# A feed-forward product by Strassen's seven block products, in two passes over k, with transposing DMAs

## The chip, the cores and the metric

The kernel runs on one core of one Trainium2 chip. The metric is the device time of one execution in microseconds (us). "Before" is the kernel as it stood, "after" the changed one.

## The reference, cut to what matters

`x` is (16, 256, 2048), `ctx` is (16, 256, 512), `W` is (2048, 2048), all float32. The change touches only the second of two steps: a layer norm of each row of x1, and a product of the 4096 rows with W and a low-rank addition to W.

```python
def ffn(x, lora_A, lora_B, W, bias, lora_weights):
    h = einsum('bsd,nrd->nbsr', x, lora_A)
    lora_out = einsum('nbsr,nor->bso', h, lora_B * coef)
    return einsum('bsd,od->bso', x, W) + bias + lora_out
x = x + tanh(g_xattn) * xattn(layernorm(x), ctx, ...)
x = x + tanh(g_ffn) * ffn(layernorm(x), ...)
```

## The kernel before, in words

The program is two blocks of hand-written engine streams, one after the other. The first block is the cross-attention over 16 batches. It stores x1 (x plus attention) in DRAM by `store_x1`, and its last stretch loads the first blocks of W. Its matrices of probabilities are turned by transposing DMAs (`turn_p`, L269). The change leaves this block alone but for small additions.

The second block is the feed-forward. Every float32 operand is split into two float16 parts, high and low, and a product is three matmuls: high by high, high by low, low by high (L1119, L1120, L1121).

**Weights.** W arrives in 16 blocks of 1 MB (`load_w_block`, L114). `unit` (TensorE) turns a 512 x 128 piece of W with four transposing matmuls (L1095) into one PSUM bank and adds the low-rank part with one float32 matmul (L1098). ScalarE rounds the bank to its high part (`w_high`, L966), VectorE makes the low part (`w_low`, L1044). There are 64 units, then the whole of W stays in SBUF as `wh` and `wl`.

**Rows.** There are 32 row tiles of 128 rows by 2048 columns. Of each tile SP loads x1 into one of four slots of `xring` (L898), VectorE takes statistics (L994), GpSimd the inverse deviation (L949) and the tile plus bias (L952), VectorE normalises (L1012) and turns 32 x 32 squares (L1024), 16 small DMAs spread the squares (L908), ScalarE makes the high parts (L973) and VectorE the low ones (L1029). TensorE then runs `product` for four column blocks of 512, 16 k tiles by three matmuls each, so 192 matmuls of 128 x 512 a tile and 6144 in all. VectorE scales each bank and adds it to `xring` (`finish`, L1038); SP stores the tile (L940; the last one by L936 in four parts). The operands of a tile are made while the tile before it is multiplied.

## Time and profile before

| | us |
|---|---|
| median of 3 runs | 2397.74 |
| lowest, highest | 2396.88, 2398.97 |
| the profiled execution | 2396.64 |
| its span in the trace | 2394.9 |
| first matmul of the row products starts | 1065.07 |
| last one starts | 2390.93 |

A row of the trace gives start, duration, engine, line, operation and operands; in brackets stands how long the engine was idle before, and what ended that. PE is TensorE, PEld its weight loads, DVE VectorE, ACT ScalarE, POOL GpSimd, SPq the queue of DMAs that SyncE issues.

### The profile page before, as it was taken

Reading aid. Unit: us, or ns where it says so; the run is one execution under the profiler, and the core shown is the slowest. Engines: PE = TensorE matmul, PEld = TensorE weight load, DVE = VectorE, ACT = ScalarE, POOL = GpSimd, SP = SyncE. Lnnn points to the kernel's source line nnn. Section 1 sums busy time; section 2 is a strip of 40 time slices with the busy share of each in tenths; the row PEclk is TensorE's granted clock in tenths of the full one; section 3 lists DMA queues with packets and bytes.
Section 4 is the critical chain, followed back from the end, with each engine's and each line's share of the span. In section 5 each row is a group of like instructions: output and inputs, shape, how many; then the busy total and the mean of one; then the engine's idle time right before and its main releaser. Section 6 shows DMA issues by size and latency. Waiting matters only on the chain.

```text
span 2394.9 us, 28578 instructions
## 1 busy us (share of the span) xinstructions
PE 2342.1 (98%) x10976; PEld 1090.9 (46%) x10976; DVE 1162.9 (49%) x2300; ACT 765.5 (32%) x1365; POOL 344.3 (14%) x251
## 2 busy tenths in 40 slices
PE   4999999999999999899999999999999999999999
PEld 2444444444444444454444444444444444444444
DVE  4777777777777677472322323232322323232320
ACT  3777777677776675340000000000000000000000
POOL 1112111211112112010110101010110101010110
PEclk7999999999999999999999999999999999999999
DMA  4777877777777956652221313122221313122210
GB/s 131 168 169 183 177 176 179 175 184 177 173 168 172 197 132 185 197 176 66 82 77 64 95 53 103 54 95 62 81 77 64 93 53 104 54 95 62 71 53 36
DMA packets 371213, 282.31 MB, mean 118 GB/s; under 512 B 295728, under 2 KB 296752, under 8 KB 362800
## 3 DMA queue, kind: packets, MB, share of 16 engines
q1 hardware_dynamic: 366512, 264.31, 42.0%
q10 hardware_dynamic: 4608, 16.78, 2.8%
q8 instruction: 56, 0.92, 0.2%
q14 instruction: 37, 0.30, 0.0%
HBM read 113.25 MB, written 67.11 MB: 75 GB/s over the span
## 4 chain that ended last, share of the span: by engine, by line
PE 58%; DVE 0%; SPq 0%; DMA 0%; issue 0%; ACT 0%; POOL 0%
PE ps_f L1119 18%; PE ps_f L1120 18%; PE ps_f L1121 18%; PE ps_w L1098 2%; PE ps_w L1095 1%; SPq L908 0%; DVE stats L994 0%; DVE wl L1044 0%; DMA u<-u2t 0%; DVE u L1012 0%; DVE u2t L1024 0%; DVE xring L1038 0%; DVE u2t L1029 0%; ACT wh L966 0%; ACT u2t L973 0%
## 5 line engine op out<-in xcount | busy, mean ns | idle before, releaser
L1119 PE MATMUL ps_f<-wh,u2t 128*128 128x512 f16 x2048 | 776.2, 379 | 2.0 <-DVE u2t L1029 2.0
L1121 PE MATMUL ps_f<-wh,u2t 128*128 128x512 f16 x2048 | 776.2, 379 | 0.0
L1120 PE MATMUL ps_f<-wl,u2t 128*128 128x512 f16 x2048 | 776.2, 379 | 0.0
L973 ACT ACTIVATE u2t<-u 128x512 f16<-128x512 f32 x128 | 70.3, 618 | 1196.7 <-DMA u<-u2t 1196.7
L1038 DVE SCALAR_TENSOR_TENSOR xring<-ps_f,a_ffn,xring 128x512 f32<-128x512 f32 x128 | 96.0, 750 | 669.1 <-PE ps_f L1121 668.3
L720 PE MATMUL ps_s<-pt,vh 128*128 128x512 f16 x1024 | 307.6, 382 | 9.3 <-issue 7.4
L1119 PEld LDWEIGHTS ps_f<-wh,u2t 128*128 128x128 f16 x2048 | 200.4, 98 | 244.4 <-issue 2.8
L1121 PEld LDWEIGHTS ps_f<-wh,u2t 128*128 128x128 f16 x2048 | 200.4, 98 | 241.6
L1120 PEld LDWEIGHTS ps_f<-wl,u2t 128*128 128x128 f16 x2048 | 200.4, 98 | 241.5
L430 ACT ACTIVATE pf<-ps_e,nbias,e_scale 128x512 f32<-128x512 f32 x256 | 199.0, 777 | 191.9 <-DVE nbias L574 191.9
L349 POOL TENSOR_TENSOR ul<-u,uh 128x512 f16<-128x512 f32 x128 | 154.9, 1213 | 641.1 <-ACT uh L411 553.5
L566 DVE TENSOR_REDUCE nmax<-ps_e 128x1 f32<-128x512 f32 x256 | 175.6, 686 | 92.3 <-PE ps_e L720 92.2
L591 DVE SCALAR_TENSOR_TENSOR pn<-pf,rinv,pn 128x512 f16<-128x512 f32 x256 | 180.9, 748 | 64.6 <-ACT pn L440 63.3
L1029 DVE TENSOR_TENSOR u2t<-u,u2t 128x512 f16<-128x512 f32 x128 | 82.4, 685 | 255.6 <-ACT u2t L973 255.6
L720 PE MATMUL ps_e<-gh,uh 128*128 128x512 f16 x512 | 194.9, 381 | 4.9 <-POOL ul L349 4.9
L720 PE MATMUL ps_s<-pt,vl 128*128 128x512 f16 x512 | 195.7, 382 | 0.0
L720 PE MATMUL ps_e<-gl,uh 128*128 128x512 f16 x512 | 194.8, 381 | 0.0
L720 PE MATMUL ps_e<-gh,ul 128*128 128x512 f16 x512 | 194.8, 380 | 0.0
L440 ACT ACTIVATE pn<-pf,rinv 128x512 f16<-128x512 f32 x256 | 170.8, 714 | 59.3 <-DVE rinv L585 48.8
L949 POOL TENSOR_TENSOR rstd<-vare,minus_half 128x1 f32<-128x1 f32 x32 | 17.6, 551 | 1151.6 <-DVE vare L1002 1151.6
L720 PE MATMUL ps_s<-uh,wsk 128*128 128x512 f16 x512 | 173.2, 379 | 0.6 <-DVE xb L600 0.6
L720 PEld LDWEIGHTS ps_s<-pt,vh 128*128 128x128 f16 x1024 | 100.5, 98 | 132.7 <-issue 14.0
(113 smaller groups left out, 1999.9 us busy)
## 6 DMA issues: line engine op xcount, KB each, us to landing
xb<-in_x SPq DMA_DIRECT2D x64, 512.0 KB, 5.3
x_scratch<-xb SPq DMA_DIRECT2D x64, 512.0 KB, 4.3
xring<-x_scratch SPq DMA_DIRECT2D x32, 1024.0 KB, 5.3
u<-u2t SPq DMA_DIRECT2D x512, 64.0 KB, 2.0
out<-xring SPq DMA_DIRECT2D x31, 1024.0 KB, 3.9
wscan<-in_L_ffn_W ACTq DMA_DIRECT2D x32, 512.0 KB, 4.2
xring<-in_L_ffn_W SPq DMA_DIRECT2D x12, 1024.0 KB, 5.2
ctxr<-in_ctx SPq DMA_DIRECT2D x16, 512.0 KB, 4.7
```

What stands on the lines that cost most here:

```text
L349: nc.gpsimd.tensor_tensor(ul[:, ct, cols], u32[:, ct, :], uh[:, ct, cols], ALU.subtract).then_inc(s_ul, 1)
L430: nc.scalar.activation(pf[:, i, :], ps_e[g % 2][:, t, :], ACT.Exp, bias=nbias[:, i:i + 1], scale=e_scale[:, b % 2:b % 2 + 1], accum_out=rs ...
L440: nc.scalar.activation(pn[:, i, 0, :], pf[:, i, :], ACT.Copy, scale=rinv[:, i:i + 1]).then_inc(s_pnh, 1)
L566: nc.vector.tensor_reduce(nmax[:, i:i + 1], ps_e[g % 2][:, t, :], AX.X, ALU.max, negate=True).then_inc(s_nmax, 1)
L591: nc.vector.scalar_tensor_tensor(out=pn[:, i, 1, :], in0=pf[:, i, :], scalar=rinv[:, i:i + 1], in1=pn[:, i, 0, :], op0=ALU.mult, op1=ALU.s ...
L720: ins = nc.tensor.matmul(dst, lhs, rhs, start=first and n == 0, stop=last and n == len(ops) - 1)
L973: nc.scalar.activation(split_part(r, 0, k), rows_part(k), ACT.Copy).then_inc(s_u2h, 1)
L1029: nc.vector.tensor_tensor(split_part(r, 1, k), rows_part(k), split_part(r, 0, k), ALU.subtract).then_inc(s_u2l, 1)
L1038: nc.vector.scalar_tensor_tensor(out=o, in0=ps_f[oc][:, :], scalar=a_ffn[:, 0:1], in1=o, op0=ALU.mult, op1=ALU.add).then_inc(s_out, 1)
L1119: nc.tensor.matmul(ps_f[oc][:, :], hi, wh[:, n, :], start=kt == 0, stop=False)
L1120: nc.tensor.matmul(ps_f[oc][:, :], hi, wl[:, n, :], start=False, stop=False)
L1121: ins = nc.tensor.matmul(ps_f[oc][:, :], lo, wh[:, n, :], start=False, stop=kt == KT - 1)
```

## The change

The 16 batches give two row tiles each. The two tiles of a batch are the two block rows, two pieces of 512 of k the two block columns, and the two halves of 1024 output columns the other block index. A **job** is one batch over one half of k (1024): its four by four blocks are multiplied with seven block products instead of eight (Winograd's form of Strassen's algorithm). There are 32 jobs: **pass 1** (k 0 to 1023, jobs 0 to 15) and **pass 2** (jobs 16 to 31). Pass 1 stores x1 plus its partial result to a new scratch tensor in DRAM (`acc_scratch`), pass 2 loads that and stores the output.

A block product i has 4 k tiles, three matmuls each, and two column halves h: 12 matmuls for each pair (i, h). There are 14 pairs a job, k = 2i + h, 168 matmuls a job and 5376 in all.

Before each pass 8 **quads** are made (16 in all): four units of W (the same matmuls as before) into four banks, and from them seven weight operands, three read from a bank (`b_high`, `b_low`) and four sums and differences (`t_make`, `t_high`, `t_low`), the latter's low parts on GpSimd. The quads use two sets of four banks in turn.

The operands of the rows: VectorE normalises the batch's half rows in place (`normalise`), GpSimd makes four sums and differences (`first_sums`, `second_sum`, `last_sum`), ScalarE and VectorE split seven operands (`u_high`, `u_low`), and four transposing DMAs (`turn`) bring them to k-major form, two of operands 0 to 3 (`turn_x`), two of 4 to 6 (`turn_y`). The stream transposes and the 512 small DMAs are gone.

The banks are emptied by: ScalarE starts the running sum with product 0 (`start_run`); VectorE adds products 2, 4 and 6 to the running sum `run`, and products 1, 3 (twice) and 5 straight to the result; GpSimd adds the running sum to the result four times (`add_run`) and in pass 2 the bias (`add_bias`). Banks a to d carry products 0 to 3, then a, b, c carry 4 to 6.

The exponents of the splits change (U2_EXP 8, W_EXP 12), the loops of the second block are unrolled, and the first block takes batch 0's statistics of x1 on its way (`sum_stats`, 8 more BN_STATS).

```diff
+            BANK = ("a", "b", "c", "d", "a", "b", "c")
+            CHAIN = {0: (0, 0), 2: (0, 1), 4: (1, 1), 6: (1, 0)}
+            DIRECT = {1: ((0, 0, 1),), 3: ((1, 1, -1), (0, 1, -1)), 5: ((0, 1, -1),)}
+            SLOT = (0, 1, 2, 3, 0, 1, 2)
+            SETS = (("a0", "a1", "b0", "b1"), ("c0", "c1", "d0", "d1"))
...
+                    def turn(job, ops, slots, los, done):
+                        sp.wait_ge(s_ulo, NP * job + los)
+                        if job >= 2:
+                            sp.wait_ge(s_prod, EV * (job - 1))
+                        sp.dma_start_transpose(
+                            out=uc[:, job % 2, ops, :, :, :].rearrange("p o h k n -> p (o h k) n"),
+                            in_=un[:, slots, :, :].rearrange("p o h c -> p (o h c)")).then_inc(s_ut[done], 16)
+                    def turn_x(job):
+                        turn(job, slice(0, 2), slice(0, 2), 2, 0)
+                        turn(job, slice(2, 4), slice(2, 4), 4, 1)
+                    def turn_y(job):
+                        turn(job, slice(6, 7), slice(2, 3), 6, 3)
+                        turn(job, slice(4, 6), slice(0, 2), 7, 2)
...
+                    for job in range(JOBS):
+                        if job == B:
+                            load_w_pair(sp, 5)
+                            sp.wait_ge(s_unit, 32 + 8)
+                            load_w_pair(sp, 6)
+                            sp.wait_ge(s_unit, 32 + 16)
+                            load_w_pair(sp, 7)
...
+                        if 0 < job < JOBS - 1:
+                            load_xh(job + 1)
+                        if job == B - 1:
+                            for r in range(CT):
+                                sp.wait_ge(s_stored[job % 2 ^ 1][r], 16 * (B // 2))
+                            load_w_pair(sp, 4)
+                        elif job + 1 < JOBS:
+                            for r in range(CT):
+                                load_acc(job + 1, r)
+                        if job + 1 < JOBS:
+                            turn_x(job + 1)
+                            store(job, 0)
+                            turn_y(job + 1)
+                            store(job, 1)
...
@@ GpSimd, pass 1 @@
+                    for job in range(B):
+                        add_run(job, 0)
+                        add_run(job, 2)
+                        if job + 1 < B:
+                            rstd2_of(job + 1)
...
+                        add_run(job, 4)
+                        if job + 1 < B:
+                            first_sums(job + 1)
+                            second_sum(job + 1)
+                            last_sum(job + 1)
+                        add_run(job, 6)
...
@@ ScalarE @@
+                    def w_quad(q):
+                        w_copy(q)
+                        b_high(q, 0, 1, 2)
+                        b_high(q, 5, 2, 3)
+                        t_high(q, 0)
+                        t_high(q, 1)
+                        b_high(q, 1, 3, 4)
+                        t_high(q, 2)
+                        t_high(q, 3)
...
@@ ScalarE, u_high @@
+                        if i in (4, 5):
+                            act.wait_ge(s_ut[0], 16 * (job + 1))
+                        elif i == 6:
+                            act.wait_ge(s_ut[1], 16 * (job + 1))
...
@@ VectorE @@
+                    def prepare(job, k):
+                        if job < B:
+                            if 4 <= k <= 7:
+                                row_stats(job, k // 2 - 2, (2 * (k % 2), 2 * (k % 2) + 1))
+                            if k == 8:
+                                row_aggregate(job)
+                        steps = (9, 10, 11, 12, 13) if job < B else (3, 4, 5, 7, 8)
+                        if k == steps[0]:
+                            normalise(job)
+                        for s, ops in zip(steps[1:], ((0, 1), (3, 2), (4, 6), (5,))):
+                            if k == s:
+                                for i in ops:
+                                    u_low(job, i)
...
+                            for k in range(EV):
+                                evict(job, k)
+                                if job + 1 < JOBS:
+                                    prepare(job + 1, k)
...
@@ TensorE @@
+                    def product(job, i, h):
+                        if h == 0 and i in (0, 2, 4, 6):
+                            pe.wait_ge(s_ut[i // 2], 16 * (job + 1))
...
+                        for k in range(HK):
+                            hi, lo = uc[:, job % 2, i, 0, k, :], uc[:, job % 2, i, 1, k, :]
+                            wh, wl = (wc[:, i, s, k, CH * h:CH * (h + 1)] for s in range(2))
+                            nc.tensor.matmul(bank[:, :], hi, wh, start=k == 0, stop=False)
+                            nc.tensor.matmul(bank[:, :], hi, wl, start=False, stop=False)
+                            ins = nc.tensor.matmul(bank[:, :], lo, wh, start=False, stop=k == HK - 1)
```

Two places in the order of the instructions. VectorE in the feed-forward, before, one row tile (xring is the result, u2 and u2t the row operands):

```order
L994 BN_STATS stats2<-xring 128x6 x4
L999 COPY idle_dve<-minus_half 128x1
L1000 BN_AGGR mv2<-stats2 128x2
L1002 TENSOR_SCALAR vare2<-mv2 128x1
L1012 TENSOR_SCALAR u2<-xring,mv2,rstd2 128x16x4x32
L1024 STREAM_TRANSPOSE u2t<-u2 128x1024 x2
L1038 SCALAR_TENSOR_TENSOR xring<-ps_f0,a_ffn,xring 128x512
L1029 TENSOR_TENSOR u2t<-u2,u2t 128x512 x2
L1038 SCALAR_TENSOR_TENSOR xring<-ps_f1,a_ffn,xring 128x512
L1029 TENSOR_TENSOR u2t<-u2,u2t 128x512 x2
```

VectorE after, the second half of a job of pass 1 (k = 8 to 13; run is the running sum, xr the result, u32n and st the float32 row operands, un their float16 parts):

```order
L1280 SCALAR_TENSOR_TENSOR run<-ps_a0,a_ffn,run 128x512
L1250 COPY idle_dve<-minus_half 128x1
L1252 BN_AGGR mv2<-stats2 128x2 x2
L1255 TENSOR_SCALAR vare2<-mv2 128x2
L1280 SCALAR_TENSOR_TENSOR run<-ps_a1,a_ffn,run 128x512
L1264 TENSOR_SCALAR u32n<-u32n,mv2,rstd2 128x1024 x2
L1294 SCALAR_TENSOR_TENSOR xr<-ps_b0,na_ffn,xr 128x512
L1269 TENSOR_TENSOR un<-u32n,un 128x512 x2
```

What moved: the normalising of the next job stands behind the bank of k = 9, and the first two split operands, which the next job's first product reads, behind the bank of k = 10; before, all of it stood ahead of the tile's first bank.

SP's queue before, one row tile (the spreads of the next tile, the store of this one, the load of a later one):

```order
L898 DMA xring<-x1_scratch 128x2048
L908 DMA u2<-u2t 32x512 x16
L940 DMA out_0<-xring 128x2048
```

SP's queue after, one job of pass 1 (u32n is the next job's half rows, xr the rows that take the result):

```order
L943 DMA u32n<-x1_scratch 128x2x1024
L950 DMA xr<-x1_scratch 128x2048 x2
L970 DMA_TRANSPOSE uc<-un 128x16x128 x2
L961 DMA acc_scratch<-xr 128x2048
L970 DMA_TRANSPOSE uc<-un 128x8x128
L970 DMA_TRANSPOSE uc<-un 128x16x128
L961 DMA acc_scratch<-xr 128x2048
```

What moved: four transposing DMAs stand between the loads and the stores of one job in the same queue, and the second store stands behind all four.

## Rows read from the trace of the kernel before

**Rows 1.** The page: the span.
```profile
span 2394.9 us, 28578 instructions
```
**Rows 2.** Windows: length, then busy time (instructions) by engine, granted clock, DMA share, GB/s.
```profile
1100.00:2380.00 1280.00, 1280.00 (x5932) 580.32 (x5931) 363.96 (x543) 65.68 (x120) 152.21 (x60) 1.00 0.23 74
```
**Rows 3.** Timeline, TensorE: the first and the last matmul of the row products.
```profile
1065.07 0.38 PE L1119 MATMUL ps_f<-wh,u2t 128*128 128x512 f16 x1 [2.03 <-DVE u2t L1029]
...
2390.93 0.38 PE L1121 MATMUL ps_f<-wh,u2t 128*128 128x512 f16 x1
```
**Rows 4.** Groups by shape, feed-forward: busy us, mean ns, idle before them.
```profile
L952 POOL TENSOR_TENSOR xring<-xring,biasg 128x2048 f32<-128x2048 f32 x32 | 144.8, 4525 | 47.3 <-DVE u L1012 47.3
L1038 DVE SCALAR_TENSOR_TENSOR xring<-ps_f,a_ffn,xring 128x512 f32<-128x512 f32 x128 | 96.0, 750 | 669.1 <-PE ps_f L1121 668.3
L1029 DVE TENSOR_TENSOR u2t<-u,u2t 128x512 f16<-128x512 f32 x128 | 82.4, 685 | 255.6 <-ACT u2t L973 255.6
L994 DVE BATCH_NORM_STATS2 stats<-xring 128x6 f32<-128x512 f32 x128 | 78.8, 677 | 0.0
...
L973 ACT ACTIVATE u2t<-u 128x512 f16<-128x512 f32 x128 | 70.3, 618 | 1196.7 <-DMA u<-u2t 1196.7
```
**Rows 5.** Timeline, the making of the weights: start, us, engine.
```profile
977.25 0.65 PE L1095 MATMUL ps_w<-ident,xring 128*128 128x128 f32 x4 [4.15 <-PEq L250]
...
979.41 1.06 PE L1095 MATMUL ps_w<-ident,xring 128*128 128x128 f32 x4
...
981.56 0.60 PE L1095 MATMUL ps_w<-ident,xring 128*128 128x128 f32 x4
...
981.86 0.69 ACT L966 ACTIVATE wh<-ps_w,fscale 128x512 f32 x1 [1.42 <-PE ps_w L1098]
...
982.71 0.75 DVE L1044 SCALAR_TENSOR_TENSOR wl<-ps_w,fscale,wh 128x512 f32 x1 [1.36 <-ACT wh L966]
982.86 0.60 PE L1095 MATMUL ps_w<-ident,xring 128*128 128x128 f32 x4
...
1054.05 2.71 DVE L1044 SCALAR_TENSOR_TENSOR wl<-ps_w,fscale,wh 128x512 f16<-128x512 f32 x4
```
**Rows 6.** The page's groups: GpSimd's low part, float16 out.
```profile
L349 POOL TENSOR_TENSOR ul<-u,uh 128x512 f16<-128x512 f32 x128 | 154.9, 1213 | 641.1 <-ACT uh L411 553.5
```
**Rows 7.** Windows at the change of blocks (the granted clock stands third from the end).
```profile
960.00:970.00 10.00, 8.12 (x39) 3.53 (x37) 4.54 (x12) 1.20 (x2) 0.00 (x0) 1.00 0.75 219
...
978.00:980.00 2.00, 2.00 (x5) 0.86 (x5) 0.00 (x0) 0.25 (x1) 0.00 (x0) 0.50 0.76 219
```
**Rows 8.** Timeline, GpSimd and VectorE: inverse deviation, then normalising.
```profile
1234.78 0.55 POOL L949 TENSOR_TENSOR rstd<-vare,minus_half 128x1 f32<-128x1 f32 x1 [34.91 <-DVE vare L1002]
...
1235.47 1.35 DVE L1012 TENSOR_SCALAR u<-xring,mv,rstd 128x2048 f32<-128x2048 f32 x1 [0.77 <-POOL rstd L949]
```
**Rows 9.** Timeline, the last transposing DMA, its source and its reader.
```profile
960.62 1.42 DVE L591 SCALAR_TENSOR_TENSOR pn<-pf,rinv,pn 128x512 f16<-128x512 f32 x2 [0.79 <-ACT pn L440]
...
962.06 1.80 SPq L269 DMA_TRANSPOSE pt<-pn  x1
...
966.47 0.59 PE L720 MATMUL ps_s<-pt,vh 128*128 128x512 f16 x2 [1.88 <-DMA pt<-pn]
```
**Rows 10.** All 128 transposing DMAs (L269), issue to landing.
```profile
DMA to landing us min/median/max: 4.2/4.4/14.1
```
**Rows 11.** The page's DMA issues: KB each, median us to landing.
```profile
xring<-x_scratch SPq DMA_DIRECT2D x32, 1024.0 KB, 5.3
...
out<-xring SPq DMA_DIRECT2D x31, 1024.0 KB, 3.9
```
**Rows 12.** Windows: the attention's steady stretch, and three row loads together.
```profile
60.00:560.00 500.00, 497.94 (x2406) 235.44 (x2405) 390.95 (x899) 356.81 (x644) 97.11 (x96) 1.00 0.76 175
...
1068.00:1070.00 2.00, 2.00 (x11) 0.88 (x9) 2.00 (x5) 0.00 (x0) 0.00 (x0) 1.00 1.03 422
```
**Rows 13.** Timeline, VectorE: the last bank's eviction.
```profile
2391.35 0.75 DVE L1038 SCALAR_TENSOR_TENSOR xring<-ps_f,a_ffn,xring 128x512 f32<-128x512 f32 x1 [9.61 <-PE ps_f L1121]
```

More of the change, by code:

```diff
@@ L38 @@
 U_EXP = 10
+U2_EXP = 8
 P_EXP = 14
@@ L870, in flamingo_kernel @@
[L870 to L891 removed]
+            NP = 7
@@ new lines, in add_run @@
+                    def add_run(job, i):
+                        r = CHAIN[i][0]
+                        for h in range(2):
+                            if i == 0:
+                                pool.wait_ge(s_run0, 2 * job + h + 1)
+                            else:
+                                pool.wait_ge(s_ev, ev_of(job, i, h))
+                            if h == 0:
+                                pool.wait_ge(s_acc_in[job % 2][r], 16 * (job // 2 + 1))
+                            if h == 0 and job >= B and i in (2, 6):
+                                pool.wait_ge(s_bias, 4 * (job - B) + {2: 1, 6: 2}[i])
+                            o = region(job, CHAIN[i], h)
+                            nc.gpsimd.tensor_tensor(o, o, run[:, h, :], ALU.add).then_inc(s_add, 1)
@@ L975, in emit, with w_copy @@
-                    def emit(i, f, r, first, last):
-                        if not last:
-                            u2_high(i + 1, r + 1, range(4))
-                    with act.Fori(0, OC - 1) as oc:
-                        for kt in range(KT):
-                            w_high(oc, kt)
-                    for kt in range(KT):
-                        w_high(OC - 1, kt)
-                        if kt in ROWS_AT:
-                            u2_high(0, 0, ROWS_AT[kt])
-                    row_tiles(emit, act)
+                    def w_copy(q):
+                        act.wait_ge(s_unit, 4 * q + 1)
+                        if q >= 2:
+                            act.wait_ge(s_tmp, 4 * (q - 2) + 2)
+                        nc.scalar.activation(tmp[:, 5 + q % 2, :], banks[SETS[q % 2][0]][:, :], ACT.Copy,
+                                             scale=fscale[:, 0:1]).then_inc(s_sb12, 1)
@@ new lines, in normalise @@
+                    def normalise(job):
+                        b = job % B
+                        dve.wait_ge(s_xh_in, 16 * (job + 1))
+                        dve.wait_ge(s_rstd2, b + 1)
+                        for r in range(CT):
+                            rows = u32n[:, r, :, :].rearrange("p i c -> p (i c)")
+                            nc.vector.tensor_scalar(rows, rows, mv2[:, b, r, 0:1], rstd2[:, b, r:r + 1],
+                                                    ALU.subtract, ALU.mult).then_inc(s_norm, 1)
@@ L1081, in _, with unit @@
                 @block.tensor
                 def _(pe):
[L1084 to L1093 removed]
+                    def unit(q, n):
+                        oi, ki = ((1, 0), (0, 0), (1, 1), (0, 1))[n]
+                        p, h, k = q // 8, q // HK % 2, q % HK
+                        bank = banks[SETS[q % 2][n]]
@@ L1125, in _ @@
-                    for kt in range(KT):
-                        unit(OC - 1, kt)
-                    def emit(i, f, r, first, last):
-                        for oc in range(OC):
-                            product(i, r, oc)
-                    row_tiles(emit, pe)
+                        o0 = 1024 * oi + CH * h
+                        nc.tensor.matmul(bank[:, :], a_half[:, CH * ki + P * k:CH * ki + P * (k + 1)],
+                                         bt[:, o0:o0 + CH], start=False, stop=True).then_inc(s_unit, 1)
```

632 lines of the change are left out of this document (383 added, 249 removed).

## The prediction

> **What bounds the kernel now.** I read the windows first. From 1100 to 2380 us TensorE is busy for all 1280 us at a granted clock of 1.00, VectorE for 364, ScalarE for 66, GpSimd for 152, and the DMA engines for 0.23 of the time [rows 2]. So the feed-forward is bound by TensorE's matmuls alone. The timeline gives their rate: 6144 matmuls start between 1065.07 and 2390.93, the last one counts as one more, and a step is 1326.07 / 6144 = 0.2158 us [rows 3]. The mean duration of a matmul in the profile is longer than that; matmuls overlap, and only the step counts. The making of the weights ahead of it (977.25 to about 1065) has a unit of TensorE work every 1.30 us at full clock (981.56 to 982.86), and VectorE and ScalarE follow with one operation each [rows 5].
>
> **The matmuls that go.** After: 5376 matmuls instead of 6144. 768 x 0.2158 = 165.7 us less. One job is 168 x 0.2158 = 36.26 us, one pass of 16 jobs 580.2 us, one pair (i, h) 2.59 us. This holds only if nothing else needs more than 36.26 us a job.
>
> **Engine loads of a job.** VectorE: 14 evictions at 0.75, 7 low parts at 0.69, 8 statistics at 0.68 and two normalisings of 1024 columns at 1.35 / 2 [rows 4, 8]: 10.5 + 4.8 + 5.4 + 1.4 = 22 us. ScalarE 9 operations of at most 0.69: 6 us. GpSimd adds 2048 float32 columns in 4.53, so 512 in 1.13 [rows 4]: 12 of them are 13.6 us, in pass 2 also four of 1024 columns, 9.1 us, sum 22.6 us. DMA: the window with three row loads in flight shows the engines full at 422 GB/s, 2.5 us a MB; a job moves 5 MB so, 12.5 us. The attention's stretch has a share of 0.76 at 175 GB/s [rows 12]; per batch (8 steps, some 53 us) it moves 5.5 MB plainly and 4 MB by transposing DMAs. 40 us of share less 14 us leaves 26 us for 4 MB: an estimate of 6.5 us a MB. A job transposes 1.75 MB: 11 us. Sum 24 of 36 us. So no engine is the bound by its sum; what is left is the order.
>
> **The order inside a job of pass 1.** Count from the job's start. Pair k ends 2.59(k+1) later, and an eviction starts 0.21 after that (2391.35 against the end of the stepping at 2391.14) [rows 3, 13]. VectorE evicts k = 8 from 23.5 to 24.3, aggregates until about 25.1, GpSimd gives the deviation (0.55, and 0.14 more to the normalising, rows 8) at 25.7. k = 9 is evicted from 26.1, and the normalising runs 26.8 to 28.2. k = 10 is evicted at 28.7, then the low parts of operands 0 and 1, ready at 30.8 (back to back VectorE starts an operation every 0.66: four in 2.71, rows 5). Now the first transposing DMA. The last one of the attention had its source ready at 962.04 and its reader started at 966.47, 4.4 us; all 128 took 4.2 to 14.1, median 4.4 [rows 9, 10]. That gives 35.2 against the 36.26 at which the next job's first matmul wants it: **hidden, with 1.1 us to spare**. The cover is the last two pairs.
>
> The second transposing DMA starts at about 33.3 (operand 2 waits for GpSimd's second sum, 31.7) and is down at 37.7; it is wanted at 36.3 + 10.4. Operand 6 waits for that landing, since it reuses the slot, and VectorE waits in order ahead of the eviction of k = 13, which so ends at 39.9, 3.6 us into the next job; its bank is wanted at 49. GpSimd's last addition ends at 41.1. SP has the third and fourth transposing DMA ahead of the second store, so the store goes out near 43 and lands near 47 to 49 (1 MB: 3.9, rows 11). Only then is the load of the second rows issued (5.3, rows 11), behind 2 MB of other loads: down near 56, 19.7 us into the job. VectorE's statistics of these rows stand at k = 6 and 7 (18.3 to 23.5). A wait of some 1 us there is made up by k = 9. So this **ring** (store, load, statistics, normalising, first transposing DMA) takes some 35 of the 36.26 us. It has little to spare; it is the weak place.
>
> **Pass 2** takes no statistics: normalising at k = 3, first transposing DMA issued by 15, all seven operands split by 25.6. More than 10 us to spare. GpSimd's additions of bias stand between those the banks wait for; the worst, product 3's second eviction, is late by about 1 us and no matmul waits. 580.2 us.
>
> **The weights, twice 8 quads.** TensorE needs 4 x 1.30 = 5.2 us a quad. VectorE has 7 operations, ScalarE 8, and they wait for each other: from the first `t_make` three VectorE operations (0.66 + 0.66 + 0.75 = 2.07), then ScalarE's `t_high` and `b_high` (1.2), VectorE's last `t_make` (0.75), ScalarE's last `t_high`, next `w_copy` and `b_high` (1.8), with handovers of 0.05 to 0.16 (ScalarE's end at 982.55 to VectorE's start at 982.71, rows 5): **6.3 us a quad**. GpSimd has 4 x 1.21 = 4.9 us [rows 6], under that. So TensorE is no longer the bound here.
>
> Pass 1: the first `t_make` can start where VectorE starts now, 982.7 [rows 5]. Seven quads more, 44.1; seven row operands are split in ScalarE's chain, 7 x 0.62 = 4.3; the third pair of W blocks is queued on SP behind two transposing DMAs, I take 1 us. The last quad's first operation is at 1032.1. The first product wants only the banks of the quad before, 1.2 us earlier: it starts at **1031**, against 1065.1 now.
>
> Between the passes, from the end T of job 15: quad 8 runs at once (first `t_make` T+3.6), quad 9 at T+9.9. The third pair of blocks reuses the space of job 15's result: eviction and addition T+2.2, store T+6.1, load of 2 MB. Nearest rows: 2 + 2 x 2.5 = 7 us from the full rate, 2 x 5.3 = 10.6 at most [rows 11, 12]. I take 9, because its pieces are shorter: T+15.3, then two units and the handover: `t_make` of quad 10 at T+19 instead of T+16.2. Five quads on it is T+50.5, and products start at **T+50** (45 to 56).
>
> **Start and end.** The attention block gets 8 statistics on VectorE, which is busy 391 of 500 us there while TensorE is busy 498 [rows 12]: nothing, at most 2 us. At the start of pass 1 the loads of jobs 0 and 1 crowd (5.5 MB at 2.5 is 14 us): I take 1 us. At the end: eviction T+0.2 to 1.0, GpSimd's addition 2.15, store of 1 MB 3.9: the span ends T+6.1; now it is 2394.9 - 2391.1 = 3.8 [rows 1, 3].
>
> **Sum**, against the profiled execution: 1031 + 580.2 + 1 + 50 + 580.2 + 6.1 = 2248.5 us of span. That execution took 2396.64 for a span of 2394.9, 1.7 more, and the median is 1.1 above it. 2248.5 + 1.7 + 1.1 = **2251 us**, a gain of 146: 166 from the matmuls and 34 from the earlier start, less 51 for the second making of the weights and 2 at the end.
>
> **Rivals.**
>
> *The ring of pass 1 is longer than a job.* For it: the 1.1 us and 1.3 us to spare above, transposing DMAs up to 14.1 us [rows 10], and four DMAs in SP's queue ahead of the store. Against: at the moment of the first transposing DMA no other transfer is due. With 2 us a job it costs 15 x 2 = 30: 2281.
>
> *The clock drops in the quads.* TensorE works 5.2 of 6.3 us there. After 4.15 us of idleness a unit took 2.16 us (977.25 to 979.41), with the granted clock at 0.50, the 1.2 GHz level [rows 5, 7]. If that held, a quad would need 8.6 instead of 6.3 us, 16 x 2.3 = 37: 2288. Against: a stretch with TensorE busy 8.1 of 10 us kept a clock of 1.00 [rows 7]. The Trainium skill, "TensorE: Matmul & The Clock Gate", section "A second HAM failure mode: psum-queue depth-cycling", says that short idling between groups of matmuls can make the clock swing between its levels; by that rule the sum is this rival's, by the row it is the forecast's.
>
> *Slower than before.* One mechanism: transposing DMAs issued behind one another and beside a store take not 4.4 but 9 us. Three of them stand in a row in pass 1's ring (first, second, then the pair ahead of the store): 3 x 4.6 = 13.8, less 2 to spare, is 12 us a job, 15 x 12 = 180: 2431. To make the kernel slower the ring must grow by 147 / 15 = 9.8 a job, which is reached from about 8.3 us a transposing DMA. The median of 4.4 with the DMA engines at 0.76 speaks against it.
>
> **Chances.** Forecast (both passes bound by TensorE) 0.62; ring longer by 0.5 to 4 us a job 0.22; clock drop or slower quads 0.09; slower 0.05; something cheaper than I took 0.02. A measurement of this kernel can tell about 0.2% from no change. Faster by more than that 0.94, within it 0.01, slower 0.05. The forecast's own range is 2242 to 2262; with the first two rivals up to about 3 us a job, 2240 to 2292.
>
> **What would show it.** Right: products start at 1031, a job every 36.3 us in both passes with TensorE busy throughout, no wait of the first matmul for a transposing DMA, T+50 between the passes, VectorE and ScalarE at a quad per 6.3 us. Wrong: in pass 1 a gap ahead of each job's first matmul, ended by uc's DMA (the ring; then VectorE's idle time stands before BN_STATS, released by a load); granted clock below 1 in the quads; VectorE's evictions waiting for GpSimd's additions.

## The result, and the profile after

The changed kernel takes **2361.19 us** (median of four runs, 2358.30 to 2364.26) beside 2397.89 us (2396.88 to 2398.97) for the kernel before: a ratio of 0.9847, interval 0.9830 to 0.9864. It is faster by 36.7 us; the prediction said 146 and its range ended at 2292. The profiled execution took 2361.84 us, with this span:

```profile
span 2360.0 us, 28275 instructions
```

The windows of pass 1's and of pass 2's steady part (length, busy time by engine, granted clock, DMA share, GB/s; the answer to [rows 2]) show where it went. Pass 2 is as forecast, TensorE busy for all 550 us. In pass 1 it is busy for 449 of 500 us, and the mean clock is 0.94:

```profile
1100.00:1600.00 500.00, 449.47 (x1973) 197.13 (x1971) 306.94 (x417) 65.89 (x108) 209.89 (x154) 0.94 0.56 163
1800.00:2350.00 550.00, 550.00 (x2550) 249.16 (x2549) 327.62 (x348) 82.71 (x131) 406.24 (x243) 1.00 0.66 187
```

TensorE's waits from 1100 to 1600 us (total, times, longest) have one line, the transposing DMA that brings a job's first operands; the timeline shows one of these waits and the first matmuls behind it:

```profile
PE ps_a L1362 <- DMA uc<-un: 50.5, 12, 5.4
```
```profile
1245.42 0.38 PE L1364 MATMUL ps_c<-wc,uc 128*128 128x512 f16 x1
1249.96 0.61 PE L1362 MATMUL ps_a<-wc,uc 128*128 128x512 f16 x1 [4.16 <-DMA uc<-un]
1250.36 0.63 PE L1363 MATMUL ps_a<-wc,uc 128*128 128x512 f16 x1
1250.79 0.63 PE L1364 MATMUL ps_a<-wc,uc 128*128 128x512 f16 x1
```

The next job starts at 1293.40; over 13 jobs (1122.90 to 1678.28) the mean is 42.7 us, where 36.26 was forecast. The four stretches of the sum, each read from TensorE's timeline:

| stretch | forecast | measured | difference |
|---|---|---|---|
| up to the first product | 1031 | 1041.25 | +10.2 |
| pass 1 | 581.2 | 675.1 (to 1716.33) | +93.9 |
| between the passes | 50 | 56.9 (to 1773.25) | +6.9 |
| pass 2 | 580.2 | 580.2 (to 2353.4) | 0 |
| to the end of the span | 6.1 | 6.6 | +0.5 |

111.5 us on top of the forecast's 2248.5 is the span measured, 2360.0. So 94 of it lie in pass 1: 84 in those 13 jobs, 9 in the first two (39.0 and 42.6 us long, where the forecast had 1 us in all for their crowded loads) and 2 in the last. That is the rival **the ring of pass 1 is longer than a job**, but by 6.5 us a job, outside the 0.5 to 4 given to it.

The ring in one job, in order of time (start, us, engine; SPq is SyncE's queue of DMAs, and a row with x2 runs from the start of the first issue to the end of the second, with what SyncE waited for between them). The job starts at 1249.96:

```profile
1256.06 3.38 SPq L970 DMA_TRANSPOSE uc<-un  x2
1259.50 0.92 SPq L961 DMA_DIRECT2D acc_scratch<-xr  x1
1260.46 0.44 SPq L943 DMA_DIRECT2D u32n<-x_scratch  x1
1260.94 4.60 SPq L950 DMA_DIRECT2D xr<-x_scratch  x2
...
1271.93 1.29 DVE L1244 BATCH_NORM_STATS2 stats<-xr 128x6 f32<-128x512 f32 x2 [5.46 <-DMA xr<-x_scratch]
...
1281.18 0.75 DVE L1280 SCALAR_TENSOR_TENSOR run<-ps_a,a_ffn,run 128x512 f32<-128x512 f32 x1
...
1282.16 3.35 DVE L1264 TENSOR_SCALAR u32n<-u32n,mv,rstd 128x1024 f32<-128x1024 f32 x2 [0.22 <-POOL rstd L1043]
...
1286.20 2.87 DVE L1269 TENSOR_TENSOR un<-u32n,un 128x512 f16<-128x512 f32 x2
...
1289.10 1.32 SPq L970 DMA_TRANSPOSE uc<-un  x1
```

Read against the forecast's marks, counted from the job's start: the store of the second half goes out at 9.5 (forecast 6.7); the first rows are there at 22.0, after a load of 11 us; the load of the second rows is issued only at 1265.22, when the store has landed, and is down at about 24; behind the first rows VectorE works through eight statistics and the evictions that have piled up, without a pause, until the last of them starts at 31.2 (the aggregate was forecast for 25.1); the normalising takes 3.35 us instead of 1.4, the two low parts 2.87 instead of 1.3; the first transposing DMA is issued at 39.1 (30.8) and its reader starts 4.3 us later (4.4). 8.3 us late less 1.1 to spare is 7.2, and this job is 43.44 long, 7.2 more than 36.26.

The window of the first rows' load, from its issue to its first reader, shows the DMA engines full (share 1.01, 353 GB/s): 3.9 MB go in 11 us. At the forecast's own 2.5 us a MB, a store and three loads are 10 us.

```profile
1260.94:1271.93 10.99, 10.99 (x52) 4.99 (x51) 1.85 (x3) 0.00 (x0) 1.26 (x1) 1.00 1.01 353
```

GpSimd in the same stretch (two lines of its timeline) shows what stood beside the normalising, two additions of the result, and beside the low parts, the sums of the operands:

```profile
1282.02 2.94 POOL L1078 TENSOR_TENSOR xr<-xr,run 128x512 f32<-128x512 f32 x2
...
1286.82 1.71 POOL L1051 TENSOR_TENSOR u32n<-u32n 128x512 f32<-128x512 f32 x1
```

The page's list of DMA issues (KB each, median us to landing) answers [rows 11], where the same kinds took 5.3 and 3.9:

```profile
u32n<-x_scratch SPq DMA_DIRECT2D x32, 1024.0 KB, 8.8
xr<-x_scratch SPq DMA_DIRECT2D x32, 1024.0 KB, 10.4
acc_scratch<-xr SPq DMA_DIRECT2D x32, 1024.0 KB, 5.7
```

### The profile page after: what moved, and what is told of

It is laid out like the page before. It is cut to its first block, busy times and chain, and to the rows that moved or that the text cites. A ratio compares the mean times of both kernels' runs of the same rounds, so it can differ in the third digit from the quotient of the medians.

```text
span 2360.0 us, 28275 instructions
## 1 busy us (share of the span) xinstructions
PE 2216.1 (94%) x10208; PEld 1025.4 (43%) x10208; DVE 1565.8 (66%) x2701; ACT 905.1 (38%) x1589; POOL 966.0 (41%) x715
## 4 chain that ended last, share of the span: by engine, by line
PE 26%; issue 11%; DMA 9%; POOL 6%; DVE 4%; SPq 2%; ACT 1%; POOLq 0%; DVEq 0%; ACTq 0%
DMA xr<-x_scratch 7%; POOL xr L1078 3%; PE ps_a L1362 2%; PE ps_b L1364 2%; PE ps_a L1364 2%; PE ps_b L1362 2%; PE ps_b L1363 2%; PE ps_a L1363 2%; PE ps_c L1364 2%; PE ps_c L1362 2%; PE ps_c L1363 2%; DVE u32n L1264 1%; PE ps_d L1364 1%; PE ps_d L1363 1%; PE ps_d L1362 1%
## 5 line engine op out<-in xcount | busy, mean ns | idle before, releaser
L1078 POOL TENSOR_TENSOR xr<-xr,run 128x512 f32<-128x512 f32 x256 | 346.2, 1366 | 363.7 <-DVE run L1280 328.1
L1179 ACT ACTIVATE un<-u32n 128x512 f16<-128x512 f32 x192 | 115.4, 625 | 831.1 <-DVE u32n L1264 537.9
L1269 DVE TENSOR_TENSOR un<-u32n,un 128x512 f16<-128x512 f32 x192 | 261.5, 1380 | 72.3 <-ACT un L1179 66.6
L1362 PE MATMUL ps_a<-wc,uc 128*128 128x512 f16 x512 | 205.7, 402 | 65.8 <-DMA uc<-un 65.2
L1363 PE MATMUL ps_a<-wc,uc 128*128 128x512 f16 x512 | 205.0, 400 | 0.0
L1364 PE MATMUL ps_a<-wc,uc 128*128 128x512 f16 x512 | 204.3, 399 | 0.0
L1294 DVE SCALAR_TENSOR_TENSOR xr<-ps_b,a_ffn,xr 128x512 f32<-128x512 f32 x64 | 48.0, 751 | 225.0 <-PE ps_b L1364 197.9
L1363 PE MATMUL ps_b<-wc,uc 128*128 128x512 f16 x512 | 194.1, 379 | 0.0
L1362 PE MATMUL ps_b<-wc,uc 128*128 128x512 f16 x512 | 194.1, 379 | 0.0
L1362 PE MATMUL ps_c<-wc,uc 128*128 128x512 f16 x512 | 194.1, 379 | 0.0
L1363 PE MATMUL ps_c<-wc,uc 128*128 128x512 f16 x512 | 194.1, 379 | 0.0
L1364 PE MATMUL ps_c<-wc,uc 128*128 128x512 f16 x512 | 194.1, 379 | 0.0
## 6 DMA issues: line engine op xcount, KB each, us to landing
xr<-x_scratch SPq DMA_DIRECT2D x32, 1024.0 KB, 10.4
xr<-acc_scratch SPq DMA_DIRECT2D x32, 1024.0 KB, 10.4
```

The source lines that it names most:

```text
L1078: nc.gpsimd.tensor_tensor(o, o, run[:, h, :], ALU.add).then_inc(s_add, 1)
L1179: nc.scalar.activation(un[:, SLOT[i], 0, :], operand(i), ACT.Copy).then_inc(s_uhi, 1)
L1269: nc.vector.tensor_tensor(un[:, SLOT[i], 1, :], operand(i), un[:, SLOT[i], 0, :], ALU.subtract).then_inc(s_ulo, 1)
L1362: nc.tensor.matmul(bank[:, :], hi, wh, start=k == 0, stop=False)
L1363: nc.tensor.matmul(bank[:, :], hi, wl, start=False, stop=False)
L1364: ins = nc.tensor.matmul(bank[:, :], lo, wh, start=False, stop=k == HK - 1)
```

## The experiments

All are compared with the kernel before on the same chip; "job" is the mean of pass 1 from TensorE's timeline, over the same 13 jobs (the third to the fifteenth).

| kernel | median us (lowest to highest) | ratio [interval] | job of pass 1, us |
|---|---|---|---|
| changed | 2361.19 (2358.30 to 2364.26) | 0.9847 [0.9830, 0.9864] | 42.7 |
| e1_no_stats | 2285.67 (2282.17 to 2286.64) | 0.9519 [0.9503, 0.9535] | 37.2 |
| e2_small_pool | 2285.30 (2280.10 to 2292.67) | 0.9520 [0.9493, 0.9547] | 37.9 |
| e3_both | 2257.67 (2256.83 to 2261.28) | 0.9405 [0.9389, 0.9421] | 36.26 |
| e6_pool_order | 2335.63 (2331.76 to 2339.04) | 0.9739 [0.9723, 0.9755] | 40.7 |
| e7_rows_first | 2359.35 (2358.59 to 2361.46) | 0.9826 [0.9810, 0.9843] | 42.5 |
| e8_two_orders | 2330.05 (2329.70 to 2330.84) | 0.9706 [0.9690, 0.9722] | 40.3 |
| e9_store_first | 2368.23 (2365.45 to 2371.22) | 0.9870 [0.9853, 0.9886] | 43.1 |
| e10_store_pool | 2339.01 (2336.64 to 2346.51) | 0.9749 [0.9726, 0.9771] | 41.2 |
| e11_fill | 2358.85 (2356.82 to 2360.82) | 0.9832 [0.9816, 0.9848] | 42.4 |
| e4_spread_w | 2352.44 (2350.39 to 2354.98) | 0.9806 [0.9790, 0.9823] | 42.7 |
| v1_stats_early | 2265.23 (2262.34 to 2270.76) | 0.9441 [0.9422, 0.9460] | 36.26 |
| v2_loads | 2251.22 (2247.67 to 2253.04) | 0.9387 [0.9371, 0.9403] | 36.26 |

### The two suspects, one at a time and together

e1_no_stats leaves out the statistics of pass 1's jobs (the first batch's values are used for all), and so the wait for the rows:

```diff
-                        dve.wait_ge(s_rstd2, b + 1)
+                        dve.wait_ge(s_rstd2, 1)
...
-                            if 4 <= k <= 7:
-                                row_stats(job, k // 2 - 2, (2 * (k % 2), 2 * (k % 2) + 1))
-                            if k == 8:
-                                row_aggregate(job)
```

> Leaves out the statistics of jobs 1 to 15 (batch 0's mean and deviation serve all rows), so the first transposing DMA no longer depends on the load of the next job's rows; VectorE's order and GpSimd's sums stay. Theory 'late rows' (the rows land 19 us into a job, and only then do statistics, normalising and splitting follow): a job of pass 1 falls from 42.5 to about 38.5 us, the rest being the stretched normalising (3.35 us) and low parts (2.88 us for two), and the kernel from 2361 to about 2300 us. Theory 'shared engines' (VectorE and GpSimd slow each other, and that alone is the cause): job stays above 41 us, kernel 2340 or more.

e2_small_pool leaves out most of GpSimd's additions (8 of 512 columns are added):

```diff
-                            nc.gpsimd.tensor_tensor(o, o, run[:, h, :], ALU.add).then_inc(s_add, 1)
+                            nc.gpsimd.tensor_tensor(o[:, 0:8], o[:, 0:8], run[:, h, 0:8], ALU.add).then_inc(s_add, 1)
```

> Leaves out most of GpSimd's adding (8 of 512 columns in the running sums and the operand sums), all waits stay. Theory 'shared engines': VectorE's normalising takes 1.4 instead of 3.35 us and a low part 0.69 instead of 1.4, so the chain to the first transposing DMA is 4 us shorter and one GpSimd addition less stands ahead of the store; a job of pass 1 about 36.5 to 38 us, kernel 2270 to 2295. Theory 'late rows' alone: those durations do not change and a job stays near 41 us, kernel 2340.

e3_both has both edits.

> Both cuts together. Both theories: pass 1 is bound by TensorE, a job 36.3 us, no matmul waits for a transposing DMA; kernel about 2266 us (2361 less 15 x 6.2). If a job stays above 37 us, there is a third cause.

Each of the first two removes most of the loss, 5.5 and 4.8 us of 6.5 us a job; together they would take away 10.3, so the job falls onto TensorE's 36.26 us and stays there. A cause judged by taking it away alone would have been given nearly the whole loss, twice.

In e1_no_stats VectorE is on time (the normalising starts 1221.36 - 1194.58 = 26.8 us into the job, the forecast's mark), and what is left, 0.9 us a job, goes with e2's edit (e3_both: 36.26). e1 takes away the statistics' own work too, eight operations of 5.1 us a job. That the wait and not this work is the loss is argued from the trace of the changed kernel, no run shows it alone: the 9.25 us of work behind the wait, begun 5.46 us earlier, would have ended at 1275.7, ahead of product k = 9, whose last matmul starts at 1278.25. In e2_small_pool the same two operations run in half the time, although VectorE still waits 5.2 us for the first rows. They come 19.1 us into the job instead of 22.0, so part of e2's gain is that the ring, shortened, brings the rows earlier in the job. VectorE's timelines of e1_no_stats, then e2_small_pool (the job starts at 1194.76):

```profile
1221.36 2.48 DVE L1262 TENSOR_SCALAR u32n<-u32n,mv,rstd 128x1024 f32<-128x1024 f32 x2
1223.76 0.74 DVE L1292 SCALAR_TENSOR_TENSOR xr<-ps_b,na_ffn,xr 128x512 f32<-128x512 f32 x1
1224.53 2.88 DVE L1267 TENSOR_TENSOR un<-u32n,un 128x512 f16<-128x512 f32 x2
```
```profile
1213.86 1.29 DVE L1245 BATCH_NORM_STATS2 stats<-xr 128x6 f32<-128x512 f32 x2 [5.19 <-DMA xr<-x_scratch]
...
1224.08 1.54 DVE L1265 TENSOR_SCALAR u32n<-u32n,mv,rstd 128x1024 f32<-128x1024 f32 x2 [0.22 <-POOL rstd L1043]
1225.53 0.75 DVE L1295 SCALAR_TENSOR_TENSOR xr<-ps_b,na_ffn,xr 128x512 f32<-128x512 f32 x1
1226.32 1.29 DVE L1270 TENSOR_TENSOR un<-u32n,un 128x512 f16<-128x512 f32 x2
```

The eviction between them, which reads a bank of PSUM, takes 0.74 or 0.75 either way: what slows is VectorE's work from SBUF alone beside GpSimd's. The groups of pass 1 (1100 to 1600 us, mean ns last) say so for the changed kernel, then for e3_both:

```profile
L1264 DVE TENSOR_SCALAR u32n<-u32n,mv,rstd 128x1024 f32<-128x1024 f32 x24 | 40.2, 1712 | 2.7 <-POOL rstd L1043 2.7
```
```profile
L1263 DVE TENSOR_SCALAR u32n<-u32n,mv,rstd 128x1024 f32<-128x1024 f32 x28 | 21.4, 806 | 0.0
```

The Trainium skill, "SBUF — State Buffer", section "SBUF: two separate sides", says that VectorE and GpSimd share a pair of SBUF ports as an exclusive lock: an operation of VectorE in its two-port mode, or with two operands in SBUF, and one of GpSimd keep each other out for a whole instruction. The trace agrees in which operations slow each other, and that evictions from PSUM are untouched. In the amount it shows less than a full exclusion: of the 1712 ns of a normalising 806 are its own, and the rest is two thirds of an addition of 1370; in the job shown two normalisings and two additions side by side are over in 3.49 us, where one after the other they would be 4.15 (2 x 0.806 + 2 x 1.27).

### Order on GpSimd

In e6_pool_order GpSimd makes the operand sums of the next job ahead of the additions of product 4, so that nothing of its own stands beside the normalising:

```diff
-                        add_run(job, 4)
...
+                        add_run(job, 4)
```

> The changed kernel, the whole computation; in pass 1 GpSimd makes the four operand sums ahead of its additions of product 4, so that no addition runs beside VectorE's normalising (3.35 us for two, beside 2.94 us of additions). If the two engines slow each other: the normalising takes under 2 us, the ring is 1.5 to 2 us shorter, a job about 41 us, kernel 2330 to 2340. But product 6's eviction then waits for the late addition, about 1 us, which may give half back: 2345. If it is not the overlap that stretches the normalising, 3.35 us stay and the kernel is at 2361 or above.

VectorE's timeline there has the normalising at the fast figure, the low part still beside a sum:

```profile
1234.43 1.53 DVE L1264 TENSOR_SCALAR u32n<-u32n,mv,rstd 128x1024 f32<-128x1024 f32 x2 [0.23 <-POOL rstd L1043]
```

1.8 us off the normalising, 2.0 off a job: what is saved in the ring comes out of the job, nearly one for one. Nothing is left out of the computation, so it is a plain gain of 1.1% (0.9739 against 0.9847).

### Order on SyncE

e7_rows_first loads the first rows of the next batch ahead of the second half of the transposing DMAs; e8_two_orders is e6 and e7 together.

```diff
                             store(job, 0)
+                            if job + 2 < B:
+                                load_acc(job + 2, 0)
                             turn_y(job + 1)
```

> The changed kernel, the whole computation, only SP's order in pass 1 changed: the first rows of the job after the next are loaded right behind the store that frees them, ahead of the transposing DMAs of operands 4 to 6, not behind both of them, the second store and the half rows (where they landed 22 us into a job, 11 us after their issue). If the late rows matter by themselves: statistics start near 13 us into a job, VectorE is back in step by k = 8, and only the stretched normalising and low parts are left, as with the statistics left out (37.3 us a job, 2286 us): 2285 to 2300. If the second rows (behind the second store) are as late: no more than 1 us a job gained, 2345.

> Both changes of order together, that of GpSimd in e6_pool_order and that of SP in e7_rows_first, the whole computation. If the two causes are those: a job of pass 1 36.3 to 36.8 us, kernel 2268 to 2278. If the waits of product 6's eviction for GpSimd's late addition now hold the chain: 2290.

In e7 the statistics start 6.5 us earlier in the job (15.5 instead of 22.0, at 1269.22 of a job started at 1253.70), and it gains 0.2 us a job; the ratio's interval overlaps the changed kernel's. The queue did not become shorter: the transposing DMAs issued next hold SyncE for 6.1 us (1.24 and 4.76, 3.4 for the pair in the changed kernel), the second store goes out behind them, and VectorE stops at the second rows instead. SyncE's and VectorE's timelines of e7_rows_first:

```profile
1261.22 6.10 SPq L970 DMA_TRANSPOSE uc<-un  x2
1267.37 0.57 SPq L961 DMA_DIRECT2D acc_scratch<-xr  x1
```
```profile
1279.21 1.29 DVE L1247 BATCH_NORM_STATS2 stats<-xr 128x6 f32<-128x512 f32 x2 [4.07 <-DMA xr<-x_scratch]
```

e8 has 40.3 against e6's 40.7, so once more little from the rows. e9_store_first puts the second store and the first loads ahead of those transposing DMAs, and e10_store_pool adds e6's edit:

```diff
                             store(job, 0)
+                            if job + 2 < B:
+                                store(job, 1)
+                                load_xh(job + 2)
+                                load_acc(job + 2, 0)
+                                turn_y(job + 1)
+                                load_acc(job + 2, 1)
```

> The changed kernel, the whole computation; in pass 1 SP issues the second store and the next half rows and first rows ahead of the transposing DMAs of operands 4 to 6, and the second rows right behind those. With only the first rows moved (e7_rows_first) the second rows landed 25.5 us into a job, since their store stood behind 6 us of transposing DMAs, and nothing was gained. If the second store's place in the queue is what makes the rows late: second rows down by 18 to 21 us into a job, a job 37.3 us as with the statistics left out, kernel 2286 (2280 to 2300). If the transposing DMAs, now later, hold VectorE or TensorE instead: above 2330.

> The same with GpSimd's order of e6_pool_order as well, the whole computation. If late rows and shared engines are the two causes, a job is 36.3 to 36.6 us and the kernel 2268 to 2275 us. If product 6's eviction, waiting for GpSimd's late addition, holds the chain: 2285 or more.

Both miss: 43.1 and 41.2, no faster than the changed kernel and e6 (the intervals overlap). Beside the store and two loads the two transposing DMAs hold SyncE for 10.6 us (4.11 and 6.38), the load of the second rows waits behind them, and VectorE's statistics of these stop it again. SyncE's and VectorE's timelines of e9_store_first (the job starts at 1208.20):

```profile
1217.36 10.59 SPq L970 DMA_TRANSPOSE uc<-un  x2
1228.00 0.57 SPq L950 DMA_DIRECT2D xr<-x_scratch  x1
```
```profile
1233.15 1.28 DVE L1251 BATCH_NORM_STATS2 stats<-xr 128x6 f32<-128x512 f32 x2 [1.33 <-DMA xr<-x_scratch]
```

The last rows come at 25.0 and TensorE waits in the middle of some jobs too. No order of SyncE's queue that was tried brings both halves early.

### Is the lower clock a cause?

Behind most waits some matmuls run at the 1.2 GHz level: in the job shown above 12 (the granted clock is 0.50 from 1249 to 1255, a step 0.427 instead of 0.216), 12 x 0.21 = 2.5 us; in the job that starts at 1122.90 seven, 1.3 us. The Trainium skill, "TensorE: Matmul & The Clock Gate", section "HAM oscillation — how this bites in real kernels", describes this picture, a wait for a DMA ahead of each group of matmuls and every group starting at the lower clock, and counts it as a loss. e11_fill keeps TensorE busy in the wait:

```diff
+                        if h == 0 and i == 0 and 0 < job < B:
+                            pe.wait_ge(s_ev, ev_of(job - 1, 4, 0))
+                            for n in range(16):
+                                nc.tensor.matmul(banks[BANK[0] + "0"][:, :], wc[:, 0, 0, n % HK, 0:P],
+                                                 wc[:, 0, 0, n % HK, 0:CH], start=True, stop=True)
```

> The changed kernel, with 16 matmuls more ahead of each first product of pass 1 (jobs 1 to 15), ahead of the wait for the transposing DMA, into the bank that the product then overwrites: 16 x 0.216 = 3.5 us of TensorE work in the place of idle time. Nothing of the result depends on them. The question is whether the 12 or so matmuls at the 1.2 GHz level that follow each idle stretch (2.56 us a job) cost time, or only fill TensorE's account. Theory: TensorE is not in the ring in pass 1 (the late rows hold VectorE, which evicts the job's last banks 6 us into the next job), so the clock costs nothing: the wait shrinks from 4.3 to below 1 to 3 us including what the higher clock sets free, the clock is 1.00, and a job stays at 42.6 us, the kernel at 2361 us, 4 either way. Rival: the lower clock is in the ring; then a job takes 40.1 us and the kernel 15 x 2.5 = 37 us less, 2324. Between: part of it.

TensorE's timeline of e11_fill has the filling and the first product behind it, at once at the full rate:

```profile
1246.33 3.62 PE L1347 MATMUL ps_a<-wc 128*128 128x512 f16 x16
1250.36 0.39 PE L1367 MATMUL ps_a<-wc,uc 128*128 128x512 f16 x1 [0.41 <-DMA uc<-un]
1250.59 0.38 PE L1368 MATMUL ps_a<-wc,uc 128*128 128x512 f16 x1
```

The job is 42.4 us instead of 42.7, and the ratios' intervals overlap. So the lower clock is there and costs next to nothing: TensorE isn't in the ring, and what it would do faster it would wait longer. The picture of the Trainium skill holds for most jobs, its loss does not in this kernel.

### The statistics out of the ring

v1_stats_early computes the whole result. The attention block takes the statistics of all batches while their values are in SBUF (it did so for the first batch only), and pass 1 prepares its operands in pass 2's order, on GpSimd too:

```diff
-                        if LAG < g <= LAG + STEPS:
+                        if g > LAG:
...
-                        steps = (9, 10, 11, 12, 13) if job < B else (3, 4, 5, 7, 8)
+                        steps = (3, 4, 5, 7, 8)
```

> The whole computation. The statistics of x1 of every batch are taken in the attention block (120 more BN_STATS there, 0.61 us each back to back, VectorE 78% busy before), and pass 1 prepares its operands in pass 2's order (normalising at k = 3). Theory 'late rows': pass 1 runs as pass 2 does, 36.3 us a job, kernel 2266 to 2275 us if the attention stays bound by TensorE. Rival: the statistics lengthen the attention block by up to 15 x 5 = 75 us, kernel about 2340.

The windows of v1_stats_early, of the attention block and of pass 1: VectorE is busy for 437 us of 500 instead of the 391 of [rows 12], and TensorE is as busy there as before; in pass 1 it is busy throughout.

```profile
60.00:560.00 500.00, 497.40 (x2410) 235.46 (x2409) 437.19 (x1000) 354.74 (x644) 104.31 (x105) 1.00 0.75 175
...
1100.00:1600.00 500.00, 500.00 (x2318) 226.69 (x2317) 252.42 (x316) 76.11 (x123) 236.15 (x166) 1.00 0.69 194
```

VectorE and GpSimd still slow each other in pass 1 (low parts at 1050 ns on average), and it is hidden. What the added statistics cost in the attention block shows in the two kernels without its wait for the loads of W (next section): the making of the weights starts at 974.37 in e4_spread_w without them and at 975.93 in v2_loads with them, 1.6 us.

### The waits for W

Outside pass 1, 17.6 us are late, and waits for W's loads stand ahead of both passes. In the attention block eight of them go out in one piece; the transposing DMA behind them holds SyncE for 9.85 us, and TensorE idles 4 us. Later the fourth pair's load stands behind two transposing DMAs: they hold SyncE for 1.8 and 1.7 us only, but the second waits for its low parts until 1017.11, and the load with it. SyncE's timeline of the changed kernel, then TensorE's:

```profile
910.13 8.29 SPq L122 DMA_DIRECT2D xr<-in_L_ffn_W  x8
918.52 9.85 SPq L280 DMA_TRANSPOSE pt<-pn  x1
...
1008.78 1.83 SPq L970 DMA_TRANSPOSE uc<-un  x1
...
1017.11 1.71 SPq L970 DMA_TRANSPOSE uc<-un  x1
1018.86 2.85 SPq L122 DMA_DIRECT2D xr<-in_L_ffn_W  x4
```
```profile
935.07 1.01 PE L753 MATMUL ps_s<-pt,vh 128*128 128x512 f16 x2 [4.01 <-issue]
...
1013.47 1.11 PE L1335 MATMUL ps_c<-ident,xr 128*128 128x128 f32 x4 [2.58 <-DVE wc L1228]
...
1028.36 1.11 PE L1335 MATMUL ps_a<-ident,xr 128*128 128x128 f32 x4 [8.10 <-DMA xr<-in_L_ffn_W]
...
1719.06 0.73 PE L1335 MATMUL ps_a<-ident,xr 128*128 128x128 f32 x4 [2.57 <-DVE xr L1294]
...
1738.84 1.11 PE L1335 MATMUL ps_a<-ident,xr 128*128 128x128 f32 x4 [7.52 <-DMA xr<-in_L_ffn_W]
```

e4_spread_w issues those eight loads one a step; v2_loads is v1 with that, with the fourth pair's load ahead of the second transposing DMA, and with half of the sixth pair's load earlier:

```diff
+                        j = g - STEPS * (B - 2) - 1
+                        if 0 <= j < 8:
+                            load_w_pair(sp, j // 4, (j % 4,))
```

> The changed kernel, the whole computation; only the first eight loads of W (512 KB each) are issued one per step of the attention's last 15 steps, not all behind one another ahead of one transposing DMA. Theory: those eight loads hold the queue, a transposing DMA of the attention comes late, and TensorE idles 4 us and runs at the lower clock for a while; so the second block starts near 977 instead of 981.5 to 987, and the kernel gains 4 to 10 us (2351 to 2357). Rival: the start moves by other causes, no gain.

> v1_stats_early with three changes of the load order: W's first loads spread as in e4_spread_w, the fourth pair of W issued ahead of the second transposing DMA, and half of the sixth pair issued as soon as the first row store of job 15 has landed. The third of TensorE's waits for W in pass 1 was 7.7 us, the one between the passes 5.1 us, each followed by a stretch at the lower clock. Expected 4 to 8 us from the start, 6 to 9 from the fourth pair, 2 to 4 from the sixth: 2265 less 12 to 21, 2244 to 2253 us. Rival: the quads are bound by VectorE and ScalarE just behind those waits, and only the start's gain is left: 2258.

In e4 the making of the weights starts at 974.37 instead of 981.46 (977.25 before the change, [rows 5]), and the ratio falls by 0.0041, 10 us (6.6 to the first product in the trace); the wait for the fourth pair stays, 7.77 us. In v2 the first product starts at 1028.70, pass 1 is 580.8 us, 49.6 lie between the passes (49.9 in v1, which has W's loads in the changed kernel's order), and the ratio is 0.9387: the best kernel here, 110 us under the changed one and 148 under the one before, with the full computation.

## Why the prediction was wrong

**TensorE's part was right.** The step of 0.2158 us, 5376 matmuls, 36.26 us a job and 580.2 a pass hold in pass 2 of the changed kernel to 0.1 us and in both passes of v1; v2's pass 1 is 580.8. So does the length of a transposing DMA (4.3 at median, 4.4 forecast), and the rival that took 9 us for it fell in pass 1. It came nearest in e9, where two of them beside a store and loads held SyncE's queue for 10.6 us.

**The ring was the failing step.** I wrote "some 35 of the 36.26 us" and named it the weak place; it is 42.7 on average. Three of its terms were sized from rows in which the resource was free:

- *Normalising 1.4 and two low parts 1.3.* They took 3.35 and 2.87. [rows 4, 8] give the operations where GpSimd did nothing or stood elsewhere; the change puts GpSimd's additions beside them. GpSimd's own additions, forecast at 1.13, took 1.27 to 1.71. I had added up the load of each engine and asked of none what ran beside it. Shown by e2 and e6; by e6 the normalising alone is 2.0 us a job.
- *Rows down at 19.7.* The loads took 10.4 at median where [rows 11] had 5.3, with a store and three loads of 1 MB in flight together and the DMA engines full; I had summed their share for a job and not asked whether the transfers fall together. The second rows were down at about 24, and the first, which VectorE wants at k = 4 and to which I gave no time, at 22.0: the wait was for them.
- *"A wait of some 1 us there is made up by k = 9".* The wait was 5.5 us. VectorE evicts in order, so four pairs' evictions pile up behind it, and with eight statistics they are 9.2 us without a pause; it catches up at 31.2, after k = 9. e1, where VectorE is on time and the job 37.2, shows the wait and the statistics together.

What the forecast's marks would be without both is e3_both: the normalising starts there at 26.8 and a job takes 36.26. The design of the sum was right, its terms were not.

**A ring adds, and TensorE hides only what is under its time.** With 1.1 us to spare on paper I gave a longer ring 0.22, and its excess 2 us. Three terms in it were bounded from one side only: with the landing at 10.6, the upper bound I did use between the passes, the ring would have been some 5 us longer, over the bound by itself.

**The quads.** The period was 5.94 us (VectorE's operations at 986.70 and 992.64), 6.3 forecast. TensorE did not idle a little in each, as "5.2 of 6.3 us" says: with two sets of banks it ran ahead, without a pause from 985 to 1003 us, and then waited for VectorE, 1.41 and 2.58 us. Behind the second of these waits (1013.47) the granted clock was 0.54 for 3 us, which cost some 1.4 us, and behind the waits for W it fell too. So the rival of a clock drop in every quad did not come; the rule of the Trainium skill that I weighed with it shows once, behind a wait of 2.58 us.

**The start.** 10.2 us late: 4.2 in the attention block, where I had priced the added statistics and not the eight loads that were moved into it; the rest is chiefly the fourth pair's load, behind which TensorE waited 8.1 where I had 1 us for such a queue and put it to the third pair (part of it absorbed, since the quads ran ahead of the forecast), and 3.4 us for a normalising of 1.4. v2_loads gets the start back, 1028.70. **Between the passes** it was 6.9 late, with a wait of 2.57 for VectorE's last eviction of pass 1 (1719.06) and of 7.52 for the sixth pair. The order of W's loads isn't what makes it late: v1, e3 and e2 have the same order and 49.9, 49.6 and 50.5 us there, e1 57.1. What they share against e1 and the changed kernel was not taken apart.

v2_loads takes 2251.22 us and I had predicted 2251. That is no point for the prediction: it is another kernel, and its agreement says that the forecast's sum was that of a ring which the change did not have.

What stays open: the first rows' load is issued 11 us into the job and takes 11 more with the DMA engines full; how much of the lateness less data would take away was not tried. Orders of the queue were tried in four kernels and moved the wait.

## What to carry to other kernels

Where a store, a load, a reduction and an operand's preparation close a ring across iterations, sum the ring with the durations that its operations have beside what the change puts next to them, and give its length a range; an engine's busy share of 60% says nothing of it. Remove suspects together as well as one by one: two causes that each "explain" all of a loss are terms of one sum above a floor. The best cure tried here was not another order but to take a step out of the ring, to a place where its input already lay on the chip.

## What the runs showed of the hardware

- VectorE and GpSimd, both on float32 in SBUF, slow each other: VectorE's normalising of 1024 columns from 0.81 to 1.71 us on average, its low parts of 512 from 0.69 to 1.12 in pass 1 and 1.68 in pass 2 (1.44 where each stood beside a sum), GpSimd's addition from 1.27 to 1.71. Evictions from PSUM keep 0.74 to 0.75.
- A transposing DMA issued while other transfers are under way can hold SyncE's queue for long: one took 1.2 to 2.3 us of it in pass 1 of the changed kernel, 4.76 beside a row load (e7), 4.11 and 6.38 beside a store and two loads (e9), and 9.85 behind eight loads of W; everything queued behind went out that much later.
- Loads of 1 MB that took 5.3 us at median before took 11.0 and 9.1 us in the job shown, with a store and other loads out and the DMA engines at a share of 1.01 and 353 GB/s.
- Behind all 13 waits of 3.4 to 6.2 us ahead of a job of pass 1 in the changed kernel TensorE ran some matmuls at its 1.2 GHz level, 7 and 12 in two jobs counted; behind waits of 0.7 us in e1_no_stats it ran at the full rate. The length of the wait alone doesn't decide: of two waits of 2.6 us in the changed kernel one was followed by the lower level and one was not, and in e6_pool_order a job behind a wait of 3.86 us ran at full rate throughout. Filling the wait gained 0.3 us a job of 42.7.
